# Band scores over 128 rows, band queries shared with GpSimd, gated tiles two ahead

### Which function is being tuned?

```python
h1 = jnp.einsum('td,efd->etf', xt, w1) + b1[:, None, :]
h3 = jnp.einsum('td,efd->etf', xt, w3) + b3[:, None, :]
a = swiglu(h1 * h3)
...
# band attention: 8 heads of 16, 4 sequences of 1024 tokens, radius 32
x_qk = jnp.where(gauge > GAUGE_THRESH, invariant, x)
Q = _linear(x_qk, Wq, bq).reshape(B, S, H, dk).transpose(0, 2, 1, 3)
K = ...
qn = Q / jnp.maximum(jnp.linalg.norm(Q, axis=-1, keepdims=True), 1e-12)
kn = ...
sim = jnp.einsum('bhid,bhjd->bhij', qn, kn)
dist = jnp.sqrt(jnp.clip(2.0 * (1.0 - sim), 0.0, 4.0))
scores = jnp.where(band[None, None], -ALPHA * dist, NEG)
attn = jax.nn.softmax(scores / TEMP, axis=-1)
Qs = jax.nn.softmax(Q, axis=-1)
Ks = jax.nn.softmax(K, axis=-1)     # their joint entropy gates attn
out = jnp.einsum('bhij,bhjd->bhid', attn, V)
```

### What does the change do?

Three parts. (1) The gated tiles have three weight buffers and three input buffers instead of two, inputs and weights are prepared two tiles ahead, and the low half of a tile's weights is copied by ScalarE. (2) In `band_queries` the loop is unrolled, three operations per trip go from VectorE to GpSimd, the buffers get deeper, and one copy of the keys is written in place of two. (3) In `band_windows` each score matmul contracts over all 128 rows: its moving side is `spread_q`, zeros in which each head's 16 rows hold that head's queries, written per trip by eight transfers; values are loaded in chunks into a buffer of two chunks.

```diff
 # gated stage
-        up_tile = [... for i in range(2)]
+        up_tile = [... for i in range(3)]
...
-            tile_high(0)
+            def tile_weights(i):            # ScalarE
+                wait(act, s.tile_h[1], i - 2)
+                nc.scalar.copy(up_tile[i % 3][:, 1, ...], up[:, :, 1, ...][:, bass.ds(experts[i], 1), :]).then_inc(s.tile_w_low, 1)
+            for i in range(3):
+                tile_weights(i)
+            tile_high(0)
+            tile_high(1)
...
+                if 0 < i and i + 2 < MAX_TILES:
+                    tile_weights(i + 2)
...
-                nc.vector.tensor_copy(up_tile[i % 2][:, :, ...], up[:, :, :, ...][:, bass.ds(experts[i], 1), :])
+                nc.vector.tensor_copy(up_tile[i % 3][:, 0, ...], up[:, :, 0, ...][:, bass.ds(experts[i], 1), :])
 # band_queries: from VectorE to GpSimd
+            def scale_plain(j):
+                nc.gpsimd.tensor_scalar(tmp[j % 2][:, :], A.xnT[...], A.use_inv[:, 1:2], None, ALU.mult)
+            def shift(j):
+                nc.gpsimd.tensor_tensor(vecs(shifted[j % 2]), vecs(qks[j % 3]), spread(vmax), ALU.subtract)
+            def units(j):
+                for m in range(2):
+                    last = nc.gpsimd.tensor_tensor(heads(unit[:, :, m, :]), heads(qks[j % 3][:, :, m, :]), by_vec(rnorm[j % 2][:, :], m), ALU.mult)
...
-                for r in range(2):
-                    nc.scalar.activation(A.knT[:, r, ...], unit_ps[1][...], ACT.Identity, scale=A.parity[:, r:r + 1])
+                nc.scalar.activation(A.knT[...], unit_ps[1][...], ACT.Copy, scale=-2.0)
 # band_windows
+                for h in range(B_HEADS):
+                    rows = slice(B_DH * h, B_DH * (h + 1))
+                    sp.dma_start(spread_q[j % 2][rows, h, :, :], A.qnT[rows, j * GROUP:(j + 1) * GROUP, :]).then_inc(s.q_in[j % 2], 16)
...
-                for r in range(2):
-                    for b in range(BATCH):
-                        for g in range(2):
-                            rows = slice(32 * (2 * half + g), 32 * (2 * half + g + 1))
-                            last = nc.tensor.matmul(sim_ps[:, 2 * half + g, ...],
-                                                    A.knT[rows, r, b, 2 * SEG * pair:2 * SEG * pair + P], A.qnT[rows, 2 * pair:2 * pair + 2, seg], ...)
+                for b in (2 * half, 2 * half + 1):
+                    last = nc.tensor.matmul(sim_ps[:, b, :].rearrange("p (h q) -> p h q", h=B_HEADS), A.knT[:, b, 2 * SEG * pair:2 * SEG * pair + P],
+                                            spread_q[j % 2][:, :, 2 * (pair % 2):2 * (pair % 2) + 2, seg], start=True, stop=True)
```

More of the change, by code:

```diff
@@ L677, in gated_stage @@
         x_tile = [r.x_tiles[:, i, :, :] for i in range(LOADS_AHEAD)]
-        up_tile = [sb(f"up_tile{i}", [P, 2, 2, 2, F], F32R) for i in range(2)]
+        up_tile = [sb(f"up_tile{i}", [P, 2, 2, 2, F], F32R) for i in range(3)]
         t3_tile, prod_tile, sig_tile, linear_tile, a_tile = ([sb(f"{n}_tile{i}", shape) for i in range(2)] for n, shape in
@@ L829, in _ @@
             turn_tile(0)
+            turn_tile(1)
             for i in range(MAX_TILES):
-                if i + 1 < MAX_TILES:
-                    turn_tile(i + 1)
+                if i + 2 < MAX_TILES:
+                    turn_tile(i + 2)
                 tile_above(i)
@@ L885, in tile_high @@
                 act.wait_ge(s.h_full[3], TRIPS)
-                wait(act, s.tile_h[1], i - 1)
-                nc.scalar.copy(x_hi[i % 2][:, 0:SLOT_ROWS], ps_t[i % 2][:, 0:SLOT_ROWS]).then_inc(s.tile_high, 1)
+                wait(act, s.tile_h[1], i - 2)
+                nc.scalar.copy(x_hi[i % X_BLOCKS][:, 0:SLOT_ROWS], ps_t[i % 2][:, 0:SLOT_ROWS]).then_inc(s.tile_high, 1)
             def tile_out(i):
@@ L897, in _ @@
             act.wait_ge(s.bias_ready, 1)
+            act.wait_ge(s.table_ready, 1)
+            act.wait_ge(s.w_low, NE)
+            experts = tile_values(nc, mybir.EngineType.Activation, r.tile_expert, MAX_TILES, E)
+            def tile_weights(i):
+                wait(act, s.tile_h[1], i - 2)
+                nc.scalar.copy(up_tile[i % 3][:, 1, :, :, :].rearrange("p a b f -> p (a b f)").unsqueeze(1),
+                               up[:, :, 1, :, :, :].rearrange("p e a b f -> p e (a b f)")[:, bass.ds(experts[i], 1), :]).then_inc(s.tile_w_low, 1)
+            for i in range(3):
+                tile_weights(i)
             tile_high(0)
+            tile_high(1)
             for i in range(MAX_TILES):
                 b = i % 2
-                if i + 1 < MAX_TILES:
-                    tile_high(i + 1)
+                if i + 2 < MAX_TILES:
+                    tile_high(i + 2)
                 act.wait_ge(s.tile_h[0], i + 1)
@@ L1050, in _ @@
             tile_low(0)
+            tile_low(1)
             for i in range(MAX_TILES):
[L1052 to L1055, removed]
+                if i + 2 < MAX_TILES:
+                    tile_low(i + 2)
+                if i + 2 < MAX_TILES:
+                    tile_weights(i + 2)
                 tile_products(i)
@@ L2035, in band_attention_stage @@
             until_band.close()
-            A.knT = ctx.enter_context(nc.sbuf_tensor("b_knT", [P, 2, BATCH, (TILES + 2) * SEG], F32, side="right"))
+            A.knT = ctx.enter_context(nc.sbuf_tensor("b_knT", [P, BATCH, (TILES + 2) * SEG], F32, side="right"))
             band_queries(nc, K, A)
+        A.spread_q = sb("spread_q", [P, B_HEADS, GROUP, P])
         band_entropies(nc, K, A)
@@ L2249, in band_queries @@
         sb = lambda name, shape, dt=F32: ctx.enter_context(nc.sbuf_tensor(f"bq_{name}", shape, dt))
[L2250 to L2254, removed]
+        tmp, xq = ([sb(f"{n}{i}", [P, BLOCK]) for i in range(2)] for n in ("tmp", "xq"))
+        qks = [sb(f"qk{i}", [P, GROUP, 2, P]) for i in range(3)]
+        shifted = [sb(f"shifted{i}", [P, GROUP, 2, P]) for i in range(2)]
+        unit, square = (sb(n, [P, GROUP, 2, P]) for n in ("unit", "square"))
         soft = [sb(f"soft{m}", [P, GROUP, P]) for m in range(2)]
-        sumsq, rnorm, vmax, vsum, vrec, root = (sb(n, [P, VECS]) for n in ("sumsq", "rnorm", "vmax", "vsum", "vrec", "root"))
+        sumsq, vmax, vsum, vrec, root = (sb(n, [P, VECS]) for n in ("sumsq", "vmax", "vsum", "vrec", "root"))
+        rnorm = [sb(f"rnorm{i}", [P, VECS]) for i in range(2)]
         total, texp, tlog = (sb(n, [P, 2 * P]) for n in ("total", "texp", "tlog"))
@@ L2267, in band_queries, with products @@
         spread = lambda ap: ap[:, :].unsqueeze(2).broadcast_to([P, VECS, B_DH])
-        @block.gpsimd
-        def _(pool):
-            for end in (0, TILES + 1):
-                for r in range(2):
-                    nc.gpsimd.memset(A.knT[:, r, :, SEG * end:SEG * (end + 1)], 0.0)
+        by_vec = lambda ap, m: ap.rearrange("p (t m h) -> p t m h", t=GROUP, m=2)[:, :, m, :].unsqueeze(3).broadcast_to([P, GROUP, B_HEADS, B_DH])
+        heads = lambda ap: ap.rearrange("p t (h d) -> p t h d", d=B_DH)
         @block.tensor
         def _(pe):
-            def products(j, p):
-                first = isinstance(j, int) and j == 0
+            def products(j):
                 pe.wait_ge(s.xq_ready, j + 1)
@@ L2281, in products, with totals @@
                 for t in range(GROUP):
-                    last = nc.tensor.matmul(qk_ps[:, t // 2, (t % 2) * 256:(t % 2 + 1) * 256], xq[:, t * P:(t + 1) * P],
+                    last = nc.tensor.matmul(qk_ps[:, t // 2, (t % 2) * 256:(t % 2 + 1) * 256], xq[j % 2][:, t * P:(t + 1) * P],
                                             A.wT[:, 0:2, :].rearrange("p m d -> p (m d)"), start=(t % 2 == 0), stop=True, skip_group_check=True)
                 last.then_inc(s.qk_full, 1)
+            def totals(j):
                 pe.wait_ge(s.qk_ready, j + 1)
                 for t in range(GROUP):
-                    last = nc.tensor.matmul(total_ps[:, 0:2 * P], A.row_ones[:, :], qks[p][:, t].rearrange("p m d -> p (m d)"),
-                                            start=(first and t == 0), stop=(not first and not isinstance(j, int)) or t == GROUP - 1,
-                                            skip_group_check=True)
+                    last = nc.tensor.matmul(total_ps[:, 0:2 * P], A.row_ones[:, :], qks[j % 3][:, t].rearrange("p m d -> p (m d)"),
+                                            start=(j == 0 and t == 0), stop=(j == TRIPS - 1 and t == GROUP - 1), skip_group_check=True)
                 last.then_inc(s.totals, 1)
@@ L2306, in turn_softs @@
                     last.then_inc(s.soft_full, 1)
-            def trip(j, p):
-                if not (isinstance(j, int) and j == TRIPS - 1):
-                    products(j + 1, 1 - p)
+            products(0)
+            products(1)
+            totals(0)
+            for j in range(TRIPS):
+                if j + 2 < TRIPS:
+                    products(j + 2)
+                if j:
+                    turn_units(j - 1)
+                if j + 1 < TRIPS:
+                    totals(j + 1)
```

(173 more changed lines are left out.)

65 lines of the change are left out of this document (29 added, 36 removed).

### Where does the old version spend its time?

One profiled execution on the slowest core, in us unless ns is written; L12 is line 12 of the kernel. 1 busy time (PEld: TensorE's weight loads), 2 busy tenths in 40 slices (PEclk: granted clock), 3 DMA queues, 4 the chain that ended last, 5 costly groups with the idle time before them and its releaser, 6 DMA issues. The chain is left out here.

```text
span 2517.1 us, 85308 instructions
## 1 busy us (share of the span) xinstructions
PE 2004.8 (80%) x34490; PEld 1659.1 (66%) x34490; DVE 1881.1 (75%) x4442; ACT 1363.1 (54%) x2226; POOL 1058.2 (42%) x977
## 2 busy tenths in 40 slices
PE   3779389999999999588849996764666689869994
PEld 3668378888888888467727995552222278647994
DVE  5879589999999998688965444697999965455443
ACT  1647344444445444355637452367999955637452
POOL 3757444445554444475746465204000000036563
PEclk7789699999999999578959997775555555669997
DMA  5133300000000000023251323003333230021324
GB/s 126 47 95 115 90 3 0 0 0 0 0 0 0 0 0 2 19 66 92 76 162 50 91 81 100 1 0 51 51 64 53 50 67 8 2 91 50 91 77 124
DMA packets 112880, 125.48 MB, mean 50 GB/s; under 512 B 24248, under 2 KB 94504, under 8 KB 112064
## 3 DMA queue, kind: packets, MB, share of 16 engines
q1 hardware_dynamic: 91760, 84.85, 14.0%
q0 software_dynamic: 18176, 37.79, 4.5%
q10 hardware_dynamic: 2768, 0.55, 0.2%
HBM read 60.00 MB, written 46.20 MB: 42 GB/s over the span
## 5 line engine op out<-in xcount | busy, mean ns | idle before, releaser
L2548 DVE CUSTOM_DVE_ANT_0 be_logs<-be_joint,be_logs 128x1024 f32<-128x1024 f32 x256 | 293.3, 1220 | 10.0 <-ACT be_logs L2531 9.0
L2531 ACT ACTIVATE be_logs<-be_joint,b_tiny 128x1024 f32<-128x1024 f32 x256 | 283.8, 1115 | 19.4 <-PE be_joint L2516 11.7
L2516 PE MATMUL be_joint<-be_parts_k,be_parts_q 64*128 64x512 f32 x512 | 202.4, 789 | 109.3 <-DVE be_sums L2548 91.3
L446 POOL DMA_INDIRECT d_pairs<-s_y_tile,s_x_tiles x156 | 178.7, 1145 | 128.3 <-DVE s_y_tile L1404 103.8
L2516 PEld LDWEIGHTS be_joint<-be_parts_k,be_parts_q 64*128 64x128 f32 x512 | 73.7, 285 | 237.8 <-DVE be_sums L2548 216.4
L1764 POOL TENSOR_TENSOR m_roped_q<-m_raw_q,kg_xn 128x512 f32<-128x512 f32 x64 | 83.3, 1302 | 327.5 <-ACT m_raw_q L1686 327.5
L446 POOL DMA_INDIRECT d_pairs<-g_y_tile,g_x_tiles x156 | 158.1, 1013 | 92.4 <-ACT g_y_tile L894 60.9
L1404 DVE TENSOR_SCALAR s_y_tile<-s_ps_y,s_x_tiles 128x128 f32<-128x128 f32 x156 | 47.5, 346 | 148.0 <-PE s_ps_y L1238 148.0
L1238 PE MATMUL s_ps_y<-s_down,s_a_tile 128*128 x1248 | 151.7, 275 | 0.0
L1238 PEld LDWEIGHTS s_ps_y<-s_down,s_a_tile 128*128 128x128 f32 x1248 | 145.9, 192 | 0.0
L1515 PE MATMUL m_front<-m_xnT,m_w_rot 128*128 128x128 f32 x1024 | 142.5, 282 | 2.0 <-DVE m_turned_q L1820 2.0
(11 more groups left out here) (503 smaller groups left out, 6169.5 us busy)
## 6 DMA issues: line engine op xcount, KB each, us to landing
g_x_tiles<-d_rows SPq DMA_DIRECT2D x78, 132.0 KB, 2.1
s_x_tiles<-d_rows SPq DMA_DIRECT2D x78, 132.0 KB, 2.1
bw_v<-b_v SPq DMA_DIRECT2D x64, 68.0 KB, 2.1
d_rows<-d_rows SPq DMA_DIRECT2D x32, 132.0 KB, 3.0
s_down<-L_ffn_We SPq DMA_DIRECT2D x16, 256.0 KB, 5.7
be_parts_q<-be_high_q SPq DMA_DIRECT2D x64, 64.0 KB, 2.3
be_parts_q<-b_soft_q SPq DMA_DIRECT2D x64, 64.0 KB, 2.3
be_parts_k<-be_high_k SPq DMA_DIRECT2D x60, 64.0 KB, 2.3
```

The source lines that it names most:

```text
L446: nc.gpsimd.indirect_dma_start(out=pairs[:, :], out_offset=bass.IndirectOffsetOnAxis(ap=x_tile[i % LOADS_AHEAD][:, h, D:D + 1].bitcast(U32 ...
L2516: last = nc.tensor.matmul(joint_ps[k % DEPTH][:, a, :], parts[b % 2][0][rows, i * P:(i + 1) * P], parts[b % 2][1][rows, half * 512:(half + ...
L2531: nc.scalar.activation(logs[k % DEPTH][:, :, :], joint_ps[k % DEPTH][:, :, :], ACT.Ln, bias=A.tiny[:, :]).then_inc(s.log_ready, 1)
L2548: nc.vector.tensor_tensor_reduce(out=flat, in0=joint_ps[k % DEPTH][:, :, :].rearrange("p a j -> p (a j)"), in1=flat, scale=1.0, scalar=0.0 ...
```

### What were the times without the change?

| what | before |
|---|---|
| median of 3 runs (lowest to highest) | 2514.02 us (2496.81 to 2515.82) |
| the profiled execution: its own time, its span | 2518.94 us, 2517.1 us |
| busy of the span: PE, DVE, ACT, POOL | 2004.8, 1881.1, 1363.1, 1058.2 us |
| mean granted TensorE clock | 0.819 |
| an ACT copy, 128x512 float32 (L1686) | 585 ns |
| a POOL operation on two inputs, 128x512 float32 (L1764) | 1302 ns |

### What was predicted before the run?

The prediction took TensorE to bound the windows, VectorE the queries, and both to be near full in the gated tiles. It summed 2514 - 38 (windows) - 18 (queries) + 4 (gated tiles) to 2462 us, range 2430 to 2510.

### What happened to the run time?

The kernel needs nearly the same time, 0.35% less.

| | before | after |
|---|---|---|
| median of 42 runs (lowest to highest), us | 2509.55 (2496.62 to 2522.49) | 2500.68 (2490.50 to 2511.42) |
| ratio, 95% interval | | 0.9965 (0.9954 to 0.9977) |
| span of the profiled execution, us | 2517.1 | 2502.9 |
| mean granted TensorE clock | 0.819 | 0.831 |

The account below looks back on a forecast made before the run.

Parts of the forecast that it names:

- The bound before: Windows stage before the change: TensorE bounds it, busy 58.86 of 60.00 us, VectorE and ScalarE about 32 each.
- The scores over 128 rows: Windows stage: 64 products of 512 columns replace about 92 us of score matmuls, 16 slow, 48 fast, near 75 us.
- The way to the other side: Windows: clock stays at half, products take 126 us, stage loses 34, kernel about 2535 us; chance of slower 0.09.
- TensorE then falls close to ScalarE ... so about 35 to 40 us are won: Windows stage: TensorE drops near ScalarE's 100 to 110 us of square roots, exponentials and copies, winning 35 to 40 us.
- The tail products: Windows stage: the tail products shorten with the rising clock, by 15 to 20 us.
- I expect no gain, 0 to 3 us lost per call: Gated tiles: ScalarE takes half the weight copy from VectorE, rising from 71 to 95 of 102 us; no gain.
- The queries: Queries stage, bound by VectorE: three operations move to GpSimd at roughly twice the time, winning about 18 us.

### Why was the prediction wrong?

The forecast was 2462 us; 2500.68 us was measured, 0.9965 of before. The main cause is the windows stage, which was to win 35 to 40 us and lost 18 (187.3 to 205.5 us in the profiles), because its scores waited for their queries: the transfers that spread them are issued by SyncE behind chunks of values. With these issues reordered alone, the kernel took 2464.63 us and the stage 163.3 us. With the windows stage and its two copies of the keys put back as they were, the kernel took 2490.38 us, 10.3 less than with the new windows, though its queries gave 7.4 us back. What gain is left comes from the gated tiles (19 us) and the queries (14 us). That the reordered kernel comes so near to the forecast is a coincidence: its windows win 24 us and not 38, and its gated tiles win what the forecast put down as a small loss.

- **The bound before, right.** TensorE bounded the windows, 58.86 of 60.00 us busy in the stretch that was read and 166.28 of 187 in the whole stage.
- **The scores over 128 rows, nearly right.** Forecast at 75 us, they took 79.5 in place of 92.5, and 65.9 us with the transfers reordered. The way to the other side, a clock that stays at half (126 us), did not come: 0.57 before, 0.73 after, 0.80 reordered.
- **"TensorE then falls close to ScalarE ... so about 35 to 40 us are won", the step that failed.** It counted engine work and no issue of transfers, nor the wait for one. Each spread of a trip's queries is eight issues of 0.59 us, each chunk of values sixteen, 11 us. In three of the seven trips TensorE stood 9 to 12 us, 29.5 in all, until the queries landed, and the clock fell with it: 1.00 between 2048 and 2058 us, then, around the longest wait, 0.70 in ten microseconds without a product and 0.62 in the ten after. The Trainium skill (TensorE: Matmul & The Clock Gate, What's actually happening) says that "the default state is throttled, and activity releases the throttle"; those three numbers agree, but the clock also fell without such a wait, to 0.58 between 2098 and 2108 us with TensorE 8.53 of 10 us busy. So the wait cost its own time and, as far as the two profiles show, part of the clock: with the transfers reordered, TensorE's idle time fell 26.3 us and its busy time 15.7, together the 42 us by which the stage shortened. How much of the 15.7 us is the spread of the clock between executions stays open; the same stage with the wait was busy 134 to 144 us in three kernels. In the medians the reordering is worth 36 us.

  The 35 to 40 us were too many even so. The terms of the forecast, 17 us off the scores and 15 to 20 off the tail products, add up to 32 to 37. With the transfers reordered TensorE was indeed busy 38.6 us less than before (166.28 to 127.70), but its idle time rose from 20.7 to 35.3 us, so the stage is 24 us shorter; with no query transfers after trip 1 it is 30 us shorter. Of the 35.3 us, 15.5 lie in the 40 us after the last scores, where 15.0 us lay before the change too; the other 19.8, against 5.7 before, lie among the scores. What holds those was not tried; ScalarE's 98.30 of 163 us is not full.
- **The tail products, mis-sized.** Of the 15 to 20 us that the clock was to take off them, 4 came: the four groups took 48.4 us before and 44.3 after (39.2 with the transfers reordered).
- **"I expect no gain, 0 to 3 us lost per call" in the gated tiles, wrong.** They won 9.1 and 10.0 us. The prediction saw two engines near full and a third one filling up, and let them cancel out. VectorE set the pace: with the low half of the weights back on it, and the third buffer and the second tile ahead kept, the kernel took 2517.14 us and both calls were as long as before, though TensorE's waits for weights were gone; it waited for VectorE at the tiles' last step instead, 12.4 us in place of 3.7. ScalarE at 96.33 of 102 us was full, as forecast, and did no harm; its copy on its own, with two buffers and one tile ahead, brought 13 of the 19 us.
- **The queries, right in size (18 us forecast, 14.2 measured) and half wrong in cause.** GpSimd's work stayed largely off the path, as said; VectorE waited 6.5 us for it. It had a price that was not counted: beside it a small VectorE operation on 128x64 values rose from 195 to 928 ns, 5.8 us over the eight trips. And with ScalarE writing two copies of the keys again the stage took 96.4 us in place of 89.0, so 7.4 of the 14.2 us are the dropped copy, which the prediction left out.

### What carries over to other kernels?

When work on a full engine is replaced by transfers, cost the issues on the engine that sends them, and place them in its program by when their reader needs them: a small urgent transfer behind sixteen less urgent ones, or behind their semaphore, waits for all of them. Before forecasting that a shift of work from one full engine to another changes nothing, find which one sets the pace; of two engines at 95% one may only look full. And where one stage can have lost what others won, compare stage by stage before looking for small effects.

### What did the runs show of the hardware that was not expected?

- The issue of a transfer, not the transfer, was the price: 0.59 us each for 32 KB and 0.6 to 0.7 us for 68 KB, one after another on SyncE, with a median of 2.0 and 2.1 us from issue to landing, and the DMA engines at a share of 0.41 while a chunk was issued. The Trainium skill (DMA: Bandwidth & Descriptors, Issuing engines are not separate DMA queues) says that issuing from several engines saves only the sequencer's time to initiate a transfer, usually small beside the transfer. One issue here was about a third of that time to landing, but issues add up on one engine: the sixteen of a chunk took 11 us, and that is what the scores waited for.
- On GpSimd the two-input operations took 1.6 to 1.7 times VectorE's time (1935 against 1225 ns for 1024 columns, 1166 against 687 for 512), but the plain scaling of 512 columns by a value per row 3.3 times (1567 against 478 ns). GpSimd's times were taken with VectorE at work beside it. The Trainium skill (GPSIMD Engine Reference, 4.1 Engine selection) calls one-input operations roughly line-rate there; this one was not.
- VectorE was, as far as the trace shows, held up by GpSimd's work. Its operation on 128x64 values took 195 ns before and 928 after, and in all eight trips it ended 0.04 to 0.06 us after the GpSimd operation that had been running beside it (1625.50 against 1625.45 us in one of them). It waits for no semaphore of GpSimd's; why it was held was not tested.
- A busy TensorE did not by itself bring the full clock. In the kernel before, filled with 32-row products, it was busy 10.00 of 10 us between 2041 and 2051 us at a granted clock of 0.50 (1.2 GHz). With the 128-row products it ran at 1.00 (2.4 GHz) between 2008 and 2018 us, 8.48 us busy.
- VectorE's copy of the weights took 684 ns for 1024 columns and 470 for 512 (419 with two buffers and one tile ahead): half of the columns saved 214 to 265 ns, less than half of the time.
